# A graph layer on one core: a re-ordered prologue, the short superblock first, and gathered items at other ticks

## The chip, the core and the metric

The kernel runs on one core of a Trainium2 chip. The metric is device time in microseconds (us), the median of several runs. In the profile the engines are PE (TensorE), DVE (VectorE), ACT (ScalarE), POOL (GpSimd) and SP (SyncE); PEld is TensorE's weight load.

## The reference

For 6250 nodes and 106250 edges, sorted by their target node `dst`:

```python
h = relu(layernorm(x))                       # 6250 x 128
agg_src  = segment_sum(h[src], dst)
agg_edge = segment_sum(edge_attr, dst)
out = x + relu(concat([h, agg_src, agg_edge], axis=1) @ W.T + b)
```

Everything is 128 features wide; h is kept as a high and a low float16 part (`h16`), so that their sum is near float32.

## The kernel before

Edges are cut into 69 batches of 1536 and a tail. The sum of edge features is made batch by batch. An **edge item** loads a batch (SP), builds one-hot matrices of the targets (DVE), sums by twelve float32 matmuls (PE, L1164), copies the result (ACT, `copy_item`), places it by a second one-hot matmul (PE, `place_item`), and adds it to `agg` at a node read from a register (DVE, `add_item`, whose `base_of` loads four bases at a time from `base_i`).

The sum of h[src] is made in two ways. For the last 25 full batches and the tail there are **gathered items**: GpSimd fetches the rows of h from `h_dram` by twelve indirect DMAs for each item (batches 44 to 68, so gathered item number 23 is item 67), three items deep, and PE sums them by 24 float16 matmuls (L1179). For the first 44 batches, and for their nodes, it goes by **counting**: nodes are taken in 804 groups of 5; of each group's edges a window of 128 is fetched from `dst` and `src` (`win_d`, `win_s`), made into a key and a lane for each edge, and for each pair of groups two matmuls of one-hot matrices (`hot`) count how often each node of h occurs. ACT copies each count to `counts` (line 695). 48 groups are a superblock; when its counts are there, 98 matmuls with h16 give the sum for its 240 nodes (`sum_counts`, L1203), and DVE adds it (`add_sums`). 804 is 16 superblocks of 48 and a last one of 36.

All is ordered by hand in **ticks**. A tick `t` below 402 counts one pair; `ITEM_AT`, `SUM_AT`, `SUM_ADD_AT`, `FINAL_AT` say what else each engine does in tick t. Items begin at tick 26, two ticks after the first superblock's last pair. Gathered items stand at ticks 28, 43, 58, ... 367, 382, 398, the tail's at 403. The final products (`final_products`, L1222 to L1224) of four node tiles follow when all their sums are added; the last one is begun ahead (`last_products_ahead`).

The **prologue** comes before tick 0. DVE compares each group's first node with the first target of every 128 edges (`find_tiles`, seven compares), PE sums that (`index_tiles` takes it), POOL fetches the seven `near` tiles, DVE finds each group's first edge in them (`find_starts`, to `start_i`), and POOL fetches the windows. In the same queues run the seven chunks of h: DVE `statistics` and `scales`, ACT `deviation` (square root), `normalize`, `high_part`, DVE `low_part`, SP the store to `h_dram`, for which all gathers of h wait (`s_store`). `make_keys(0)`, `turn_keys(0)` and `turn_lanes(0)` make the first 128 groups' keys. PE turns h (`turn_h`, ten half chunks before tick 0, four later), the src rows for the gathers' indices, and the weights. `rel_of_rows` makes, from the dst rows, each edge's place within its batch; `turn_rel` turns it at tick 12.

## Time and profile before

| | |
|---|---|
| median of 3 runs | 491.38 us (491.24 to 496.51) |
| the profiled execution | 493.72 us, its span 491.9 us |
| PE busy | 426.4 us, 87% |
| DVE, ACT, POOL busy | 350.6, 302.1, 347.5 us |
| POOL's gathers of h | 300, 314.7 us |

The span in 40 slices of 12.3 us; a digit is the busy share in tenths, PEclk is TensorE's granted clock:

```profile
PE   1005777799899999999999999999999999998995
DVE  6994767797876877677777767777778678766611
ACT  8859874366875676466655755666567456664510
POOL 2647688777777877777777777777777777777700
PEclk9999958799999999999999999999999999999999
GB/s 233 207 218 174 83 43 134 143 167 200 181 210 225 197 209 213 216 221 192 234 202 202 196 207 246 215 183 229 214 203 233 174 259 200 226 193 152 57 49 29
```

PE is busy nearly all the time from the ninth slice on; before that are the prologue and the first ticks. A group's row gives the count, busy us, mean ns of one, and the engine's idle time before it with what ended it. A POOL share of 7 in every slice is the issue of one gather after another.

### The profile page before, as it was taken

The page shows a single profiled execution, that of the slowest core. Times are in us where ns is not written, and L with a number is a line of the kernel's source. Part 1 is how long each engine was busy: PE and PEld are TensorE (multiplying, and loading weights), DVE is VectorE, ACT ScalarE, POOL GpSimd, SP SyncE. Part 2 cuts the span into 40 slices and gives each one's busy share as a digit, 9 for nine tenths or more (in the row PEclk, how much of TensorE's full clock was granted, in tenths as well). Part 3 has the DMA queues.
Part 4 walks back from the last instruction along what each step waited for, and adds up shares of the span by engine and source line. Part 5 has one row for each costly group of instructions (what it writes and reads, how often), then busy time and mean ns, then how long its engine had stood idle before and what let it go on. Part 6 is the DMA issues. An engine that isn't in the chain of part 4 may idle for free.

```text
span 491.9 us, 14023 instructions
## 1 busy us (share of the span) xinstructions
PE 426.4 (87%) x5370; PEld 351.6 (71%) x5370; DVE 350.6 (71%) x941; ACT 302.1 (61%) x597; POOL 347.5 (71%) x340
## 2 busy tenths in 40 slices
PE   1005777799899999999999999999999999998995
PEld 1005535578688878887887788878887888887894
DVE  6994767797876877677777767777778678766611
ACT  8859874366875676466655755666567456664510
POOL 2647688777777877777777777777777777777700
PEclk9999958799999999999999999999999999999999
DMA  9876314456667676776776768767777686765211
GB/s 233 207 218 174 83 43 134 143 167 200 181 210 225 197 209 213 216 221 192 234 202 202 196 207 246 215 183 229 214 203 233 174 259 200 226 193 152 57 49 29
DMA packets 74555, 90.61 MB, mean 184 GB/s; under 512 B 7719, under 2 KB 69224, under 8 KB 74487
## 3 DMA queue, kind: packets, MB, share of 16 engines
q1 hardware_dynamic: 63767, 68.47, 46.2%
q0 software_dynamic: 10720, 21.20, 16.3%
q8 instruction: 46, 0.75, 0.6%
q14 instruction: 22, 0.18, 0.1%
HBM read 83.24 MB, written 6.40 MB: 182 GB/s over the span
## 4 chain that ended last, share of the span: by engine, by line
PE 68%; POOL 9%; DVE 8%; issue 5%; ACT 5%; DMA 3%; DVEq 1%; SPq 0%; ACTq 0%
PE bank L1203 27%; PE bank L1248 16%; PE bank L1164 10%; POOL gathered L550 8%; PE bank L1192 4%; PE bank L1222 2%; PE bank L1224 2%; PE bank L1179 2%; PE bank L1223 2%; ACT hx L625 2%; DVE hot L954 2%; ACT counts L695 2%; DMA counts<-in_dst,at_tile_i 1%; POOL counts L550 1%; PE bank L1129 1%
## 5 line engine op out<-in xcount | busy, mean ns | idle before, releaser
L550 POOL DMA_INDIRECT gathered<-h_dram,idx x300 | 314.7, 1049 | 92.4 <-issue 92.1
L695 ACT CAST counts<-bank 128x490 f16<-128x490 f32 x402 | 228.1, 575 | 97.6 <-PE bank L1248 87.5
L1203 PE MATMUL bank<-counts,h 128*128 128x240 f16 (+1 forms) x1666 | 223.9, 265 | 0.0
L1203 PEld LDWEIGHTS bank<-counts,h 128*128 128x128 f16 x1666 | 160.0, 97 | 14.8
L1248 PE MATMUL bank<-hot 128*128 128x245 f16 x804 | 157.7, 279 | 14.8 <-DVE hot L960 7.3
L954 DVE TENSOR_TENSOR hot<-key,iota_key 128x980 f16<-128x980 f16 x201 | 133.5, 664 | 34.1 <-PE bank L1248 31.9
L1248 PEld LDWEIGHTS bank<-hot 128*128 128x128 f16 x804 | 69.1, 101 | 48.2 <-issue 24.4
L960 DVE TENSOR_TENSOR hot<-lane,iota_lane 128x512 f16<-128x512 f16 x201 | 84.4, 420 | 0.0
L941 DVE TENSOR_TENSOR agg<-agg,bank 128x104 f32 x96 | 25.0, 261 | 64.1 <-PE bank L1192 52.8
L687 ACT COPY part<-bank 128x128 f32<-128x128 f32 x96 | 25.4, 265 | 66.8 <-PE bank L1164 46.0
L1164 PE MATMUL bank<-edge_rows,onehot 128*32 128x128 f32 x1662 | 61.6, 281 | 0.0
L1164 PEld LDWEIGHTS bank<-edge_rows,onehot 128*32 128x32 f32 x1662 | 42.4, 111 | 13.6 <-issue 12.6
L1192 PE MATMUL bank<-place,part 128*128 128x104 f32 x188 | 36.8, 278 | 3.5 <-issue 2.7
L890 DVE TENSOR_TENSOR onehot<-rel,iota 128x384 f32<-128x384 f32 x69 | 38.3, 555 | 0.0
L1192 PEld LDWEIGHTS bank<-place,part 128*128 128x128 f32 x188 | 28.6, 192 | 8.2 <-issue 4.3
L915 DVE TENSOR_TENSOR place<-iota,shift_in 128x104 f32<-128x104 f32 x94 | 24.4, 260 | 0.0
L625 ACT ACTIVATE hx<-hx,shift,rstd 128x128 f32<-128x128 f32 x49 | 19.5, 479 | 7.6 <-DVE shift L784 7.6
L972 DVE TENSOR_TENSOR bank<-bank,b_all 128x512 f32<-128x512 f32 (+2 forms) x13 | 8.4, 648 | 22.1 <-PE bank L1224 22.1
L1135 PE MATMUL bank<-ident,counts 25*128 25x25 f32 x12 | 1.6, 286 | 24.6 <-POOL counts L569 24.6
L1224 PE MATMUL bank<-wT,agg 128*128 128x128 f32 x98 | 18.9, 276 | 0.6 <-DVE counts L976 0.6
L1135 PEld LDWEIGHTS bank<-ident,counts 25*128 25x128 f32 x12 | 1.4, 205 | 24.7 <-POOL counts L569 24.7
L1222 PE MATMUL bank<-wT,hx 128*128 128x128 f32 x94 | 18.8, 282 | 0.0
(140 smaller groups left out, 279.3 us busy)
## 6 DMA issues: line engine op xcount, KB each, us to landing
edge_rows<-in_edge_attr SPq DMA_DIRECT2D x69, 768.0 KB
gathered<-h_dram,idx POOLq DMA_INDIRECT x300
x_ring<-in_x SPq DMA_DIRECT2D x11, 256.0 KB
result<-x_ring SPq DMA_DIRECT2D x11, 256.0 KB, 2.5
hx<-in_x SPq DMA_DIRECT2D x6, 448.0 KB, 6.8
h_dram<-h SPq DMA_DIRECT2D x6, 448.0 KB
agg<-in_dst SPq DMA_DIRECT2D x1, 414.0 KB
gathered<-in_dst SPq DMA_DIRECT2D x1, 384.0 KB
```

The lines of the kernel that those rows point to most:

```text
L550: pool.indirect_dma_start(out=dest, out_offset=None, in_=table, in_offset=bass.IndirectOffsetOnAxis(ap=index, axis=0)).then_inc(done, 16)
L625: last = nc.scalar.activation(hx[:, t, :], hx[:, t, :], ACT.Identity, bias=shift[:, t:t + 1], scale=rstd[:, t:t + 1])
L695: nc.scalar.copy(counts[s % 2][:, :, 2 * GN * n:2 * GN * (n + 1)], cnt[t % 2][:, 0:2 * KEYW].rearrange("p (n a) -> p a n", a=TILES)).then_ ...
L890: nc.vector.tensor_tensor(onehot[:, e % 2, :, :], rel[:, :, i:i + 1].broadcast_to([P, JK, W1]), iota[:, 0:W1].unsqueeze(1).broadcast_to([P ...
L954: nc.vector.tensor_tensor(hot[:, m % 2, :, 0:KEYW, :], key[:, m * HB:(m + 1) * HB].rearrange("p (q g) -> p q g", g=2).unsqueeze(2).broadca ...
L960: nc.vector.tensor_tensor(hot[:, m % 2, :, KEYW:KEYW + P, :], lane[:, m * HB:(m + 1) * HB].rearrange("p (q g) -> p q g", g=2).unsqueeze(2) ...
L1164: last = nc.tensor.matmul(sum1[n % 2][W1 * j:W1 * (j + 1), 0:P], onehot[0:rows_, e % 2, j * KK + k, :], edge_rows[0:rows_, e % 2, j, k, :] ...
L1192: nc.tensor.matmul(placed_sum[:, 0:W2], part[0:rows_, n % 2, :], to, start=True, stop=True).then_inc(s_i2, 1)
L1203: last = nc.tensor.matmul(sums[s % 2][:, 0:SB_SIZE[s] * GN], h16[:, n // 2, n % 2, :], counts[s % 2][:, n // 2, 0:SB_SIZE[s] * GN], start= ...
L1222: nc.tensor.matmul(o, hx[:, t, :], wT[:, 0, :], start=True, stop=False)
L1224: last = nc.tensor.matmul(o, agg[:, 1, t * P:(t + 1) * P], wT[:, 1, :], start=False, stop=(n != NQ - 1 or t == q1 - 1))
L1248: last = nc.tensor.matmul(cnt[t % 2][:, g * KEYW:(g + 1) * KEYW], hot[:, m % 2, q, KEYW:KEYW + P, g], hot[:, m % 2, q, 0:KEYW, g], start=T ...
```

## The change

- The superblock of 36 groups is now the first, not the last. `superblock(t)` and `SB_END` replace the division by its size; items begin at tick 20, and the last superblock's 98 sum matmuls of 240 columns are spread over ticks 403 to 408. Node tiles are cut at tile 29 in place of 30; four finals, not three, use banks of their own.
- Gathered items stand at ticks 26, 41, 57, ... 367, 383, 399, and 403.
- Prologue on DVE: `iota_key` first; `find_tiles` in two parts around `statistics(0)` and `scales(0)`; `find_starts` in two parts (four and three columns) ahead of low parts 1 and later; low parts 1 and 2 in chunks 4 and 5's turns, 3 to 5 after all chunks, then `make_keys(0)`, then low part 6. On POOL the windows' gathers wait for each part, and the cast of the dst rows is gone (DVE reads the integers). On PE and ACT the keys and lanes are turned and copied before the src rows, the weights and most of h.
- The batches' first nodes (`base_i`) are loaded from `dst` by a DMA of 69 single words, in place of a matmul and a copy (`take_bases`). The register loads of the bases lose their bounds check.
- `rel_of_rows` is split and moves from tick 6 to ticks 3 and 5, its turn from 12 to 8. The keys of rounds 1 and 2 are made at ticks 24 to 48 in eight steps, three ticks apart; checks of the inputs move from ticks 28 to 72 to ticks 56 to 78, the clearing of agg's middle from 66 to 80.

```diff
     TURN_AT = {2 * n: TURNED_EARLY + n for n in range(2 * CHUNKS - TURNED_EARLY)}
-    CLEAR_AT = {66: 0, 70: 1, 74: 2, 78: 3}
+    CLEAR_AT = {80: 0, 82: 1, 84: 2, 86: 3}
+    KEYS_AT = {24: (1, 0), 27: (1, 1), 30: (1, 2), 33: (1, 3), 39: (2, 0), 42: (2, 1), 45: (2, 2), 48: (2, 3)}
...
+
+    SB_SIZE = [GROUPS - (NSB - 1) * SBG] + [SBG] * (NSB - 1)
+    SB_GROUP = [sum(SB_SIZE[:s]) for s in range(NSB + 1)]
...
-    LAST_TILE = (NSB - 1) * SBN // P
+    LAST_TILE = SB_GROUP[NSB - 1] * GN // P
...
-    FIRST_ITEM = SBP + 2
+    FIRST_ITEM = SB_END[0] + 2
     ITEM_AT = {}
     for g in range(GATHERS):
-        ITEM_AT[FIRST_ITEM + 2 + (PAIRS - FIRST_ITEM - 6) * g // (GATHERS - 1)] = ("g", COUNT_BATCHES + g)
+        ITEM_AT[FIRST_ITEM + 6 + (PAIRS - FIRST_ITEM - 9) * g // (GATHERS - 1)] = ("g", COUNT_BATCHES + g)
...
-        first = SBP * (s + 1) + 2
-        ticks = range(first, min(first + SBP - 3, PAIRS)) if s < NSB - 1 else range(PAIRS + 1, PAIRS + 3)
+        ticks = range(SB_END[s] + 2, min(SB_END[s + 1] - 1, PAIRS)) if s < NSB - 1 else range(PAIRS + 1, PAIRS + 7)
         for n, t in enumerate(ticks):
             SUM_AT[t] = (s, n * SUMS // len(ticks), (n + 1) * SUMS // len(ticks))
-        SUM_ADD_AT[min(SBP * (s + 2) + 1, PAIRS + 1) if s < NSB - 1 else PAIRS + 4] = s
+        SUM_ADD_AT[min(SB_END[s + 1] + 1, PAIRS + 1) if s < NSB - 1 else max(ticks) + 1] = s
...
+            sp.dma_start(base_i[0:1, 0:FULL], at(dst, 0, [[edges, 1], [BATCH, FULL]]), allow_slow_non_contiguous=True).then_inc(s_base, 16)
             sp.dma_start(rows_i[0:FULL, :], dst[0:FULL * BATCH].rearrange("(n e) -> n e", e=BATCH)).then_inc(s_dst, 16)
...
-            pool.wait_ge(s_start, 1)
             for c in range(GCH):
                 rest = int(c > 0)
+                pool.wait_ge(s_start, 1 if c < EARLY_CHUNKS else 2)
                 gather(win_d[:, c, :], from_dst, start_i[:, c:c + 1], s_wind[rest])
                 gather(win_s[:, c, :], from_src, start_i[:, c:c + 1], s_wins[rest])
-                if c == 0:
-                    pool.wait_ge(s_dst, 16)
-                    pool.tensor_copy(rows[0:FULL, :], rows_i[0:FULL, :]).then_inc(s_rowsf, 1)
+                if c == EARLY_CHUNKS - 1:
                     pool.wait_ge(s_src, 16)
                     pool.tensor_copy(srcs[0:GATHERS, :], srcs_i[0:GATHERS, :]).then_inc(s_srcf, 1)
 
...
+            float_lanes(0)
+            for k in range(2):
+                copy_turned_h(k)
+            copy_lanes(0, cnt[1], 0)
             copy_idx()
-            for k in range(4):
-                copy_turned_h(k)
-            float_lanes(0)
-            for k in range(4, 6):
-                copy_turned_h(k)
-            copy_lanes(0, half[1], 3 * P)
-            for k in range(6, TURNED_EARLY):
+            for k in range(2, TURNED_EARLY):
                 copy_turned_h(k)
...
+            def first_of_tiles():
                 dve.wait_ge(s_first, 32)
                 then(nc.vector.tensor_copy(firsts[:, :], first_tiles[:, :, 0]))
-                for c in range(FTC):
+
+            def find_tiles(c0, c1):
+
+                for c in range(c0, c1):
                     last = nc.vector.tensor_scalar(later[:, c, :], group5, firsts[:, c:c + 1], None, ALU.is_gt)
-                last.then_inc(s_later, 1)
+                if c1 == FTC:
+                    last.then_inc(s_later, 1)
 
             def index_tiles():
                 dve.wait_ge(s_tile, 1)
...
                 for j in range(J):
-                    r = rows[0:FULL, j * SPAN:(j + 1) * SPAN]
-                    nc.vector.tensor_scalar(r, r, lo[0:FULL, j:j + 1], None, ALU.subtract)
+                    span = slice(j * SPAN, (j + 1) * SPAN)
+                    last = nc.vector.tensor_scalar(rows[0:FULL, span], rows_i[0:FULL, span], lo[0:FULL, j:j + 1], None, ALU.subtract)
+                then(last)
+
+            def shift_of_rows():
                 then(nc.vector.tensor_tensor(spread[0:FULL, :].rearrange("n (j w) -> n j w", j=J),
                                              lo[0:FULL, :].unsqueeze(2).broadcast_to([FULL, J, W1]),
...
                                                op0=ALU.max, op1=ALU.subtract).then_inc(s_lo, 1)
 
-            def find_starts():
-                for c in range(GCH):
+            def find_starts(c0, c1):
+
+                for c in range(c0, c1):
                     dve.wait_ge(s_near[c], 16)
                     last = nc.vector.tensor_scalar(near_lt[:, c, :], near[:, c, :], first_node[:, c:c + 1], None, ALU.is_lt)
                 then(last)
-                then(nc.vector.tensor_reduce(within[:, :], near_lt, AX, ALU.add))
-                then(nc.vector.scalar_tensor_tensor(out=start[:, :], in0=at_tile[:, :], scalar=float(P), in1=within[:, :],
-                                                    op0=ALU.mult, op1=ALU.add))
-                then(nc.vector.tensor_scalar(start[:, :], start[:, :], float(edges - P), None, ALU.min))
-                nc.vector.tensor_copy(start_i[:, :], start[:, :]).then_inc(s_start, 1)
-                nc.vector.tensor_scalar(limit[:, :], start[:, :], -1.0, float(COUNTED), ALU.mult, ALU.add)
+                then(nc.vector.tensor_reduce(within[:, c0:c1], near_lt[:, c0:c1, :], AX, ALU.add))
+                then(nc.vector.scalar_tensor_tensor(out=start[:, c0:c1], in0=at_tile[:, c0:c1], scalar=float(P),
+                                                    in1=within[:, c0:c1], op0=ALU.mult, op1=ALU.add))
+                then(nc.vector.tensor_scalar(start[:, c0:c1], start[:, c0:c1], float(edges - P), None, ALU.min))
+                nc.vector.tensor_copy(start_i[:, c0:c1], start[:, c0:c1]).then_inc(s_start, 1)
+                if c1 == GCH:
+                    nc.vector.tensor_scalar(limit[:, :], start[:, :], -1.0, float(COUNTED), ALU.mult, ALU.add)
 
             def make_keys(r, part):
 
...
-                                                                      max_val=nodes - 1)
+                                                                      max_val=nodes - 1, skip_runtime_bounds_check_because="dst holds nodes, from 0 to nodes - 1")
                     for k in range(n):
...
 
-            find_tiles()
+            nc.vector.tensor_copy(iota_key[:, :, :], iota[:, 0:KEYW].unsqueeze(2).broadcast_to([P, KEYW, 2]))
+            first_of_tiles()
+            find_tiles(0, 4)
             statistics(0)
+            scales(0)
+            find_tiles(4, FTC)
+            statistics(1)
             index_tiles()
-            scales(0)
-            statistics(1)
-            nc.vector.tensor_copy(iota_key[:, :, :], iota[:, 0:KEYW].unsqueeze(2).broadcast_to([P, KEYW, 2]))
             for c in range(1, CHUNKS):
+                scales(c)
                 if c + 1 < CHUNKS:
                     statistics(c + 1)
-                scales(c)
-                low_part(c - 1)
+                if c == 1:
+                    low_part(0)
+                if c == 2:
+                    find_starts(0, EARLY_CHUNKS)
                 if c == 3:
-                    find_starts()
-            low_part(CHUNKS - 1)
+                    find_starts(EARLY_CHUNKS, GCH)
+                if c == 4:
+                    low_part(1)
+                if c == 5:
+                    low_part(2)
+            for c in range(3, CHUNKS - 1):
+                low_part(c)
             for part in range(4):
                 make_keys(0, part)
+            low_part(CHUNKS - 1)
             copy_keys(0)
             dve.wait_ge(s_keyc, 2)
             group_keys(0)
...
-                    dve.wait_ge(s_basec, 1)
+                if t == 5:
+                    shift_of_rows()
+                if t == FIRST_ITEM - 2:
+                    dve.wait_ge(s_base, 16)
+                    dve.wait_ge(s_relc, 3)
                     dve.wait_ge(s_clear, 4)
-                if t == 28:
+                if t in KEYS_AT:
+                    make_keys(*KEYS_AT[t])
+                if t == 36:
+                    copy_keys(1)
...
-                pe.wait_ge(s_keyc, 2)
+                pe.wait_ge(s_wT, 1)
                 by_jk = rows[0:FULL, :].rearrange("n (j p k) -> n j k p", j=J, k=KK)
...
                     nc.tensor.transpose(turned_rel(jk), by_jk[:, jk // KK, jk % KK, :], ident[0:FULL, 0:FULL])
-                nc.tensor.transpose(turned[1][:, 5 * FULL:6 * FULL], spread[0:FULL, :], ident[0:FULL, 0:FULL])
-                nc.tensor.matmul(turned[1][0:1, 6 * FULL:7 * FULL], lo[0:FULL, 0:1], ident[0:FULL, 0:FULL], start=True,
-                                 stop=True).then_inc(s_relT, 1)
+                nc.tensor.transpose(turned[1][:, 5 * FULL:6 * FULL], spread[0:FULL, :], ident[0:FULL, 0:FULL]).then_inc(s_relT, 1)
 
             def turn_h(k):
                 c, (t0, t1) = k // 2, HALVES[k % 2]
...
 
+            for k in range(3):
+                turn_h(k)
+            pe.wait_ge(s_tilei, 1)
+            turn_keys(0)
+            turn_lanes(0, cnt[1], 0)
+
             pe.wait_ge(s_srcf, 1)
             by_jk = srcs[0:GATHERS, :].rearrange("n (j p k) -> n j k p", j=J, k=KK)
             for jk in range(JK):
                 last = nc.tensor.transpose(half[1][:, c * P:(c + 1) * P], w_sb[:, c, :], ident[:, :])
             last.then_inc(s_wTp, 1)
 
-            for k in range(6):
-                turn_h(k)
-            pe.wait_ge(s_wT, 1)
-            turn_lanes(0, half[1], 3 * P)
-            pe.wait_ge(s_tilei, 1)
-            turn_keys(0)
-            for k in range(6, TURNED_EARLY):
+            for k in range(3, TURNED_EARLY):
                 turn_h(k)
 
             def sum_edges(i):
...
```

DVE in the prologue, around `find_starts` (`near_lt` and `near` lie in `counts`); first before:

```order
L790 SCALAR_TENSOR_TENSOR h<-hx,h 128x7x128
L773 BN_STATS stats<-hx 128x6 x7
L776 BN_AGGR mv<-stats 128x2 x7
L783 RECIPROCAL rstd<-std 128x7
L784 SCALAR_TENSOR_TENSOR shift<-mv,rstd 128x7
L790 SCALAR_TENSOR_TENSOR h<-hx,h 128x7x128
L796 TENSOR_SCALAR counts<-counts,first_node 128x128 x7
L798 TENSOR_REDUCE within<-counts 128x7
L799 SCALAR_TENSOR_TENSOR start<-at_tile,within 128x7
L801 TENSOR_SCALAR start<-start 128x7
L802 CAST start_i<-start 128x7
L803 TENSOR_SCALAR limit<-start 128x7
L773 BN_STATS stats<-hx 128x6 x7
```

and of the change:

```order
L796 SCALAR_TENSOR_TENSOR h<-hx,h 128x7x128
L789 RECIPROCAL rstd<-std 128x7
L790 SCALAR_TENSOR_TENSOR shift<-mv,rstd 128x7
L779 BN_STATS stats<-hx 128x6 x7
L782 BN_AGGR mv<-stats 128x2 x7
L803 TENSOR_SCALAR counts<-counts,first_node 128x128 x4
L805 TENSOR_REDUCE within<-counts 128x4
L806 SCALAR_TENSOR_TENSOR start<-at_tile,within 128x4
L808 TENSOR_SCALAR start<-start 128x4
L809 CAST start_i<-start 128x4
L789 RECIPROCAL rstd<-std 128x7
L790 SCALAR_TENSOR_TENSOR shift<-mv,rstd 128x7
```

`find_starts` stood between chunk 3's scales and chunk 4's statistics, all seven columns at once. Now its first four columns are ahead of chunk 3's scales, and no low part is near it.

DVE at the end of the prologue, where `agg` holds the windows' keys; before:

```order
L783 RECIPROCAL rstd<-std 128x7
L784 SCALAR_TENSOR_TENSOR shift<-mv,rstd 128x7
L790 SCALAR_TENSOR_TENSOR h<-hx,h 128x7x128 x2
L812 TENSOR_SCALAR agg<-agg 128x128
L813 TENSOR_SCALAR agg<-agg 128x128
L819 TENSOR_TENSOR agg<-agg,first_node 128x128
L821 SCALAR_TENSOR_TENSOR agg<-agg 128x128
L825 TENSOR_SCALAR agg<-agg 128x128
L830 CAST key<-bank 128x128
```

and of the change:

```order
L789 RECIPROCAL rstd<-std 128x7
L790 SCALAR_TENSOR_TENSOR shift<-mv,rstd 128x7
L796 SCALAR_TENSOR_TENSOR h<-hx,h 128x7x128 x3
L820 TENSOR_SCALAR agg<-agg 128x128
L821 TENSOR_SCALAR agg<-agg 128x128
L827 TENSOR_TENSOR agg<-agg,first_node 128x128
L829 SCALAR_TENSOR_TENSOR agg<-agg 128x128
L833 TENSOR_SCALAR agg<-agg 128x128
L796 SCALAR_TENSOR_TENSOR h<-hx,h 128x7x128
L838 CAST key<-bank 128x128
```

Low part 6 stood ahead of the five key steps and is now behind them, with low parts 3 to 5 ahead of them.

PE from the first tile search to tick 0's first pair (`counts` holds src rows and weights, `agg` keys and lanes); before:

```order
L1094 MATMUL bank<-ones,h 128x1 x49
L1135 MATMUL bank<-ident,counts 128x25 x12
L1141 MATMUL bank<-ident,counts 128x128 x3
L1129 MATMUL bank<-ident,hx 128x128 x21
L1109 MATMUL bank<-ident,agg 128x128
L1102 MATMUL bank<-ident,agg 128x128
L1129 MATMUL bank<-ident,hx 128x128 x14
L1248 MATMUL bank<-hot 128x245 x2
```

and of the change:

```order
L1113 MATMUL bank<-ones,h 128x1 x49
L1146 MATMUL bank<-ident,hx 128x128 x11
L1121 MATMUL bank<-ident,agg 128x128
L1128 MATMUL bank<-ident,agg 128x128
L1158 MATMUL bank<-ident,counts 128x25 x12
L1164 MATMUL bank<-ident,counts 128x128 x3
L1146 MATMUL bank<-ident,hx 128x128 x24
L1264 MATMUL bank<-hot 128x245 x2
```

The keys and lanes have moved ahead of the src rows and the weights; 24 transposes of h, where 14 stood, are now between them and the first pair.

## Rows read from the trace of the kernel before

**Rows 1.** The chain of waits, 440 to 460 us (start us, us, what).

```profile
442.97 4.48 DMA gathered<-h_dram,idx
448.85 0.84 PE bank L1164 x24
```

**Rows 2.** The page's costliest groups, the gathers of h.

```profile
L550 POOL DMA_INDIRECT gathered<-h_dram,idx x300 | 314.7, 1049 | 92.4 <-issue 92.1
```

**Rows 3.** Who waited for whom, 60 to 492 us (total us, times, longest us).

```profile
PE bank L1179 <- DMA gathered<-h_dram,idx: 1.5, 2, 1.2
```

**Rows 4.** GpSimd's timeline (start us, us, engine line op, xcount, idle before).

```profile
50.94 1.05 POOL L550 DMA_INDIRECT agg<-in_src,start_i  x1 [0.30 <-issue]
53.26 0.94 POOL L550 DMA_INDIRECT gathered<-h_dram,idx  x1 [1.27 <-issue]
...
61.28 2.68 POOL L550 DMA_INDIRECT gathered<-h_dram,idx  x1 [0.30 <-issue]
...
378.13 0.94 POOL L550 DMA_INDIRECT gathered<-h_dram,idx  x1 [0.30 <-issue]
```

**Rows 5.** Busy time, 300 to 400 us: PE, PEld, DVE, ACT, POOL, clock.

```profile
300.00:400.00 100.00, 98.97 (x1326) 83.08 (x1324) 75.58 (x187) 63.22 (x125) 77.02 (x76) 1.00 0.72 217
```

**Rows 6.** TensorE's timeline, gathered item 19.

```profile
383.11 0.52 PE L1179 MATMUL bank<-gathered,onehot 128*32 128x128 f16 x24
```

**Rows 7.** Timelines of VectorE and SyncE, end of the prologue.

```profile
46.01 1.09 DVE L790 SCALAR_TENSOR_TENSOR h<-hx,h 128x896 f16<-128x896 f32 x1 [2.58 <-ACT h L633]
...
47.53 0.40 SPq L494 DMA_DIRECT2D h_dram<-h  x1
...
48.06 0.23 DVE L825 TENSOR_SCALAR agg<-agg 128x128 f32<-128x128 f32 x1
```

**Rows 8.** Timelines of VectorE, GpSimd, ScalarE, 5 to 35 us.

```profile
5.48 4.26 DVE L741 TENSOR_SCALAR h<-gathered,firsts 128x896 f16<-128x896 f32 x7
13.28 1.15 POOL L550 DMA_INDIRECT counts<-in_dst,at_tile_i  x1 [9.93 <-DVE at_tile_i L747]
28.72 0.29 DVE L796 TENSOR_SCALAR counts<-counts,first_node 128x128 f32<-128x128 int32 x1 [0.49 <-DMA counts<-in_dst,at_tile_i]
30.57 0.17 DVE L802 CAST start_i<-start 128x7 int32<-128x7 f32 x1
33.05 1.66 DVE L784 SCALAR_TENSOR_TENSOR shift<-mv,rstd 128x7 f32<-128x7 f32 x1
33.20 1.48 POOL L567 CAST agg<-agg 69x1536 f32<-69x1536 int32 x1
34.75 2.80 ACT L625 ACTIVATE hx<-hx,shift,rstd 128x128 f32<-128x128 f32 x7 [5.09 <-DVE shift L784]
```

**Rows 9.** DMA issues by line, the prologue's gathers (median us to landing).

```profile
counts<-in_dst,at_tile_i POOLq DMA_INDIRECT x7, 7.0
agg<-in_dst,start_i POOLq DMA_INDIRECT x7, 3.7
```

**Rows 10.** TensorE's timeline, 37 to 53 us.

```profile
37.08 1.56 PE L1135 MATMUL bank<-ident,counts 25*128 25x25 f32 x12 [24.59 <-POOL counts L569]
...
49.94 3.13 PE L1129 MATMUL bank<-ident,hx 128*128 128x128 f32 x14
```

**Rows 11.** ScalarE's timeline, the count copies of ticks 0, 20 and 26.

```profile
53.50 0.57 ACT L695 CAST counts<-bank 128x490 f16<-128x490 f32 x1
...
70.67 1.05 ACT L695 CAST counts<-bank 128x490 f16<-128x490 f32 x2 [0.27 <-PE bank L1248]
...
74.81 0.57 ACT L695 CAST counts<-bank 128x490 f16<-128x490 f32 x1 [0.44 <-PE bank L1248]
```

**Rows 12.** VectorE's timeline, an add behind a register load.

```profile
85.26 0.26 DVE L941 TENSOR_TENSOR agg<-agg,bank 128x104 f32 x1 [1.74 <-issue]
```

**Rows 13.** The chain of waits, sums of two superblocks (240 and 180 columns).

```profile
457.25 0.61 PE bank L1203 x6
...
477.38 3.90 PE bank L1203 x49
```

84 lines of the change are left out of this document (37 added, 47 removed).

## The prediction

> **What bounds the kernel now.** I read the chain of waits first, then the costliest groups and who waited for whom, then the timelines of single engines. The chain is TensorE's nearly everywhere, but for the last 52 us before 447 it is GpSimd's: one indirect gather after another, until the last one of item 67's rows (gathered item number 23, counted from 0) starts at 442.97 and its data are there 4.48 us later, at 447.45 [rows 1]. GpSimd's 300 such gathers are 314.7 us busy, 1.049 each, and nearly all of its 92.4 us of idle time before them is issue, 0.30 each [rows 2]. In the waits TensorE stands before gathered rows only twice, 1.5 us in all [rows 3]. So the gathers run without a pause from 53.26 [rows 4]: 442.97 is the 288th of them, and (442.97 - 53.26) / 287 = 1.358 us each, 16.3 us for an item of twelve. TensorE needs an item every 15.4 ticks. Between 300 and 400 it is busy 98.97 of 100 us [rows 5], and it comes to gathered item 19 at 383.11 [rows 6], whose last gather started at 378.13 [rows 4] and so landed at about 382.6: 0.5 us of slack. **Two chains of nearly equal length**: TensorE's work, and GpSimd's gathers from their start. A gain in TensorE's early ticks alone is lost at the next late item.
>
> **When can the gathers start?** They wait for all of h to be stored. The last low part runs 46.01 to 47.10 on VectorE, the last store is issued 47.53, and GpSimd, free at 51.99 [rows 4], starts at 53.26: 6.16 us after that low part [rows 7]. So I follow the prologue.
>
> First edges. Two inserted steps (statistics and scales of chunk 0, 2.4 us, and some wait for ScalarE's square root) now split the seven compares of 0.61 us [rows 8], so the first near gather moves from 13.28 to about 16.5 (bounds 15.7 and 17.5). Its fourth is issued 3.9 later, at 20.4, and lands 7.0 later by the near gathers' own median, or 3.7 later by the window gathers' [rows 9]: 27.4 or 24.1. I take 27.4, since the same edge loads are in flight then. Reduction and three small steps took 28.72 to 30.74 for seven columns [rows 8]; for four I take 1.5: first starts at 28.9, 1.8 earlier.
>
> ScalarE's row. Before, chunk 4's normalization waited 5.09 us, to 34.75, because find_starts, statistics and a blocked shift stood in VectorE's queue: 30.74 to 33.05 is limit, statistics and reciprocal, and the shift then took 1.66 [rows 8]. Now chunk 3 is the one that waits, to about 29.2; chunk 4 follows after statistics, the other three columns (1.8) and scales, at 29.2 + 2.3 + 1.8 = 33.3, 1.45 ahead of before. Chunks 5 and 6 follow at 3.8 each, as low parts 1 and 2 are now put there: ScalarE ends about 1.3 earlier.
>
> That shift is a good row for a rule. It ended at 34.71, GpSimd's cast of the dst rows at 34.68, while the start_i cast, on as small a tile, takes 0.17 [rows 8]. The change deletes that cast on GpSimd, so I count 1.5 of the shift gone; the cast of the src rows stays, at about 39 now, and if it held one step as long (1.5), the start below would gain nothing: I take 0. The Trainium skill, "SBUF — State Buffer" (section "SBUF: two separate sides"), says VectorE and GpSimd share a port pair by an exclusive lock, also for a VectorE operation with two SBUF inputs against a GpSimd one that reads SBUF; the row agrees. By that rule the remaining cast does hold such a step if one meets it, and the sum would be 0.8 less of a gain.
>
> End of the prologue. Low parts 3, 4 and 5 now stand together (3 x 1.09), then the key steps (1.2: from 47.10 to 48.29 [rows 7]), then low part 6. From chunk 6's scales at 40.7: 44.0, 45.2, 46.3 (before 47.10). Keys are ready at 45.2 against 48.3, but TensorE must then still do keys and lanes, twelve small turns (1.56), three weights, and 24 transposes at 3.13 / 14 = 0.22 us each [rows 10]: 45.3 + 0.6 + 1.6 + 0.7 + 5.3 = 53.5. Earlier keys give no earlier first tick (52.9 before). The windows end earlier (start 1.8 earlier, one 1.48 cast fewer), GpSimd is free at about 48.7, and that hides behind the store. **Gather start: 46.3 + 6.16 = 52.5**, gain 0.8; bounds are the key steps' and windows' end, 49.9, and 56 (rival C).
>
> **The ticks.** Tick 0's copy is at 53.5, tick 20's at 70.67, tick 26's at 74.81 [rows 11]. rel_of_rows moves from tick 6 to 3 and 5, the turn from 12 to 8: same work, earlier; I leave tick 20 at 70.8. Sums and items now begin at tick 20, 4.0 us before; six more counted pairs follow (6 x 0.22), net 2.7. The spans' checks and the keys of later rounds are spread. The register loads lose their bounds check: one of them made VectorE sit 1.74 us in issue [rows 12] while TensorE had nothing; some 23 loads of up to 1.3 saved, mostly beside TensorE work, perhaps 3 to 5 us on the path between ticks 20 and 60. TensorE would be 6 to 9 us ahead. All of it ends in waits for gathered rows: the items keep about their ticks (26 to 399 against 28 to 398), at 15.54 ticks apart.
>
> The new base load is 69 single words on the SP queue; it is needed at tick 18, some 50 us later, which hides it. Without that cover its landing would stand before the first add. The cast of iota_key, now ahead of everything, hides in VectorE's wait for the first load; were that load there already, it would push every step behind it by its own length. The clearing of agg's middle and the checks of spans move to ticks 56 to 86, where TensorE is the later engine; without that they would hold VectorE for some us, as now before tick 40.
>
> **After item 23.** It is at tick 383 (before 382). TensorE's work behind it: one edge item less (0.84 + 0.2 [rows 1]), one pair less (0.22), sums 178 x 0.61/6 = 18.1 against 98 x 0.61/6 + 98 x 3.90/49 = 17.8 [rows 13]; the last superblock is now a full one. Finals are 13 tiles in both. Sum -0.9, and 0.2 back for a last final of three tiles: -0.7. The route by item 24 (15.3 us later, then 29 us of work with ten final tiles, the last sums and the tail) gives the same within 0.3.
>
> **Sum**: start -0.8, tail -0.7, and -0.8 for GpSimd's pace: gathers take 0.94 at best and 1.049 in the mean, the worst, 2.68, lies in tick 10's burst [rows 4] of one-hot building after rel_of_rows; that burst is now split. Bounds for this term: -3 (an early pace like the late one) and +2 (TensorE's quicker ticks pack VectorE denser). Together -2.3: on the profiled execution's 493.72 us (span 491.9) 491.4, and on the median 491.38, which is 2.3 below that execution, **489.1**.
>
> **Rivals.** A (0.55) is the above, 487 to 491.5.
> B (0.13): near gathers land in 3.7, everything up to the last low part is 2 to 3 earlier, start at 50.3: 487.0. For: fewer stores in flight at that time. Against: all seven took about 7.0 [rows 9].
> C (0.12), slower: three stores of 448 KB now go out within 3 us, with low part 6's right behind. If the last waits for them, at 2.0 us each (448 KB at 234 GB/s, the fastest of the page's 40 slices), the gathers start as late as 56 and it ends at 493.0. It decides from a store landing 1.5 us later than forecast. Against: the queue was also busy in 47 to 53 before.
> D (0.08): gathers slow down; the excess over 0.94 is (1.049 - 0.94) x 300 = 33 us [rows 2], and 10% more is +3.3: 492.4. By the same page's port rule this is what denser VectorE operations with two inputs do.
> E (0.12): GpSimd is no bound (its pace improves by 2% or more, as ticks are calmer), and TensorE's lead of 6 to 9 stays: 482.5 to 485.
>
> The change not doing what it says: keys earlier without an earlier tick 0 is already in A.
>
> **Numbers.** 1% (4.9 us) is what I take as telling a change from none. Range 483.5 to 493.5: it takes in B, C and D, and of E the upper half; left out are the rest of E and the edges, less than 2 in 10. Faster by over 1%: E, half of B, a little of A, 0.23. Slower by over 1%: the far end of C, 0.04. Rest 0.73.
>
> **What would show it.** First gather of h at 52.5 (50.3 in B, over 54 in C); tick 0's copy near 53.9; TensorE at gathered items from the fifth or so waiting for DMA, 5 to 9 us in total, against 1.5; GpSimd still without any wait for TensorE; item 23's rows at about 446. It is wrong if TensorE still waits only once or twice, or if the first gather is more than 2 us from 52.5.

## The result, and the profile after

The changed kernel takes **500.57 us** (median of 4, 497.49 to 501.84) against 491.77 for the kernel before (4 runs beside it): ratio 1.0155, 95% interval 1.0115 to 1.0195, 8.8 us slower by the medians. Forecast were 489.1 us, in a range of 483.5 to 493.5, and most likely no change that can be told. The profiled execution took 497.49 us, with a span of 495.7, and is the quickest of the four.

The page of the changed kernel: the slices, the chain by engine, and the group of the gathers.

```profile
PE   0401879997999999999999998999999999999995
POOL 2548577787777777777777777777778777778700
PEclk9999959999999999999999999999999999999999
...
POOL 39%; PE 37%; issue 13%; DVE 5%; ACT 2%; DMA 2%; DVEq 0%
...
L559 POOL DMA_INDIRECT gathered<-h_dram,idx x300 | 317.0, 1057 | 96.2 <-issue 96.2
L700 ACT CAST counts<-bank 128x490 f16<-128x490 f32 x402 | 228.2, 574 | 92.0 <-PE bank L1264 84.4
```

The chain by engine before:

```profile
PE 68%; POOL 9%; DVE 8%; issue 5%; ACT 5%; DMA 3%; DVEq 1%; SPq 0%; ACTq 0%
```

TensorE is busy earlier, yet GpSimd's share of the chain goes from 9% to 39%. The share says who came last, not how late: in e5 below, which is as fast as the kernel before, it is 59%. The gathers cost 1.057 each against 1.049 [rows 2]. Who TensorE waited for from 54 us to gathered item 24 (total us, times, longest):

```profile
PE bank L1264 <- DVE hot L968: 10.3, 15, 2.2
PE bank L1264 <- ACT counts L700: 6.5, 16, 0.8
PE bank L1196 <- DMA gathered<-h_dram,idx: 3.3, 5, 1.0
```

And before, in the same stretch, for VectorE's one-hots:

```profile
PE bank L1248 <- DVE hot L960: 7.3, 7, 3.5
```

Before, two waits for gathered rows cost 1.5 us in all [rows 3]. TensorE's early lead was real: the count copy of tick 50 began at 101.47 against 108.69. By tick 100 2.6 us of it were left (157.48 against 160.12), by tick 200 nothing (263.6 against 263.4). From 100 us on the waits for one-hots are 7.4 us, where they were 1.5.

Now GpSimd at its start and at the last gather of item 24, and SyncE's store (start, duration, what, idle before):

```profile
49.47 1.25 POOL L559 DMA_INDIRECT agg<-in_src,start_i  x1 [0.30 <-issue]
55.82 1.03 POOL L559 DMA_INDIRECT gathered<-h_dram,idx  x1 [5.10 <-issue]
...
462.98 0.94 POOL L559 DMA_INDIRECT gathered<-h_dram,idx  x1 [0.30 <-issue]
464.23 2.08 POOL L559 DMA_INDIRECT gathered<-h_dram,tail_s  x1 [0.30 <-issue]
...
48.52 1.20 SPq L503 DMA_DIRECT2D h_dram<-h  x1
```

The first gather of h starts at 55.82, 2.56 us after that of before [rows 4], and the 300th ends at 463.92 against 459.11. VectorE ahead of it:

```profile
40.20 2.33 DVE L796 SCALAR_TENSOR_TENSOR h<-hx,h 128x896 f16<-128x896 f32 x1
42.76 3.09 DVE L796 SCALAR_TENSOR_TENSOR h<-hx,h 128x896 f16<-128x896 f32 x3
46.95 1.14 DVE L796 SCALAR_TENSOR_TENSOR h<-hx,h 128x896 f16<-128x896 f32 x1
```

Low part 6 ends at 48.09 (47.10 in [rows 7]); from there to the first gather it is 7.73 us, not 6.16.

**A sum that holds for every run below.** In each profile the gaps between the 300 gathers add up to 91.1 us, none over 0.32: after the first, no gap is longer than an issue takes. The shortest gather is 0.94. So the last gather of item 24 ends at the first gather's start + 300 x 0.94 + 91.1 + what the gathers take above 0.94, their **excess** (the page's busy time of the group less 282.0). For the kernel after: 55.82 + 373.1 + 35.0 = 463.9. Before: 53.26 + 373.1 + 32.7 = 459.1. The span then ends 31.8 later (32.8 before). The expectations below give an excess 0.3 to 0.4 lower, as they add up rounded gathers. What comes after the 300th gather is not fixed: where TensorE reaches item 24 late anyway, a longer excess makes it shorter (e16).

| run | median us | first gather | excess, profiled | 300th ends | to the end |
|---|---|---|---|---|---|
| before | 491.8 | 53.26 | 32.7 | 459.11 | 32.8 |
| after | 500.6 | 55.82 | 35.0 | 463.92 | 31.8 |
| e1 | 496.5 | 56.42 | 32.1 | 461.62 | 31.7 |
| e2 | 498.7 | 52.01 | 41.5 | 466.66 | 32.0 |
| e3 | 501.3 | 55.70 | 34.8 | 463.67 | 33.9 |
| e4 | 501.2 | 54.99 | 38.3 | 466.45 | 31.8 |
| e5 | 491.0 | 51.85 | 31.3 | 456.32 | 33.0 |
| e6 | 478.6 | 54.75 | 7.7 | 435.56 | 40.7 |
| e7 | 498.6 | 55.40 | 33.2 | 461.77 | 35.5 |
| e8 | 494.1 | 52.46 | 32.3 | 457.92 | 32.5 |
| e9 | 499.7 | 55.62 | 36.7 | 465.48 | 32.9 |
| e10 | 495.4 | 55.36 | 32.8 | 461.30 | 31.9 |
| e11 | 494.5 | 55.45 | 32.1 | 460.70 | 31.8 |
| e12 | 493.7 | 52.08 | 34.3 | 459.47 | 31.8 |
| e13 | 500.4 | 55.76 | 35.9 | 464.73 | 32.7 |
| e14 | 496.1 | 55.44 | 34.0 | 462.61 | 32.1 |
| e15 | 501.5 | 51.89 | 43.1 | 468.14 | 31.6 |
| e16 | 489.7 | 51.91 | 35.6 | 460.63 | 28.7 |
| e17 | 498.9 | 55.66 | 35.7 | 464.48 | 32.2 |
| e18 | 492.3 | 52.33 | 37.7 | 463.16 | 27.8 |

Medians are of the timed runs, the other columns of one profiled execution, so a small difference between two values of excess shows nothing by itself: the four executions of the changed kernel lie 4.4 us apart. Of e18's twelve executions two belong to the slow state, and its median is that of the other ten. By the medians the usual excess is about 38.1 in the changed kernel and 30.8 before (estimates: 500.57 less 1.79 outside the span, less 55.82, 373.1 and 31.8; 491.77 less 1.79, 53.26, 373.1 and 32.8): the profiled execution was the quickest of the four after, and lay above the median before.

### The profile page after: what moved, and what is told of

Its sections match the earlier page's. It is cut to its first block, busy times and chain, and to the rows that moved or that the text cites. A ratio compares the mean times of both kernels' runs of the same rounds, so it can differ in the third digit from the quotient of the medians.

```text
span 495.7 us, 13834 instructions
## 1 busy us (share of the span) xinstructions
PE 424.6 (86%) x5368; PEld 349.2 (70%) x5368; DVE 349.8 (71%) x944; ACT 302.3 (61%) x597; POOL 348.3 (70%) x339
## 4 chain that ended last, share of the span: by engine, by line
POOL 39%; PE 37%; issue 13%; DVE 5%; ACT 2%; DMA 2%; DVEq 0%
POOL gathered L559 36%; PE bank L1219 15%; PE bank L1264 8%; PE bank L1181 5%; PE bank L1209 2%; POOL agg L559 2%; PE bank L1238 2%; DMA counts<-in_dst,at_tile_i 2%; PE bank L1240 2%; ACT agg L607 1%; PE bank L1239 1%; PE bank L1196 1%; DVE hot L962 1%; DMA gathered<-h_dram,idx 1%; POOL counts L559 1%
## 5 line engine op out<-in xcount | busy, mean ns | idle before, releaser
L1264 PE MATMUL bank<-hot 128*128 128x245 f16 x804 | 156.7, 278 | 17.4 <-DVE hot L968 10.3
L1264 PEld LDWEIGHTS bank<-hot 128*128 128x128 f16 x804 | 67.8, 101 | 51.0 <-DVE hot L968 23.6
L898 DVE TENSOR_TENSOR onehot<-rel,iota 128x384 f32<-128x384 f32 x69 | 38.1, 552 | 0.0
L980 DVE TENSOR_TENSOR bank<-bank,b_all 128x512 f32<-128x512 f32 (+1 forms) x13 | 8.3, 638 | 31.5 <-PE bank L1240 31.5
L1121 PE MATMUL bank<-ident,agg 128*128 128x128 f32 x7 | 1.4, 297 | 26.6 <-DVE agg L833 26.6
```

The lines of the kernel that those rows point to most:

```text
L898: nc.vector.tensor_tensor(onehot[:, e % 2, :, :], rel[:, :, i:i + 1].broadcast_to([P, JK, W1]), iota[:, 0:W1].unsqueeze(1).broadcast_to([P ...
L1264: last = nc.tensor.matmul(cnt[t % 2][:, g * KEYW:(g + 1) * KEYW], hot[:, m % 2, q, KEYW:KEYW + P, g], hot[:, m % 2, q, 0:KEYW, g], start=T ...
```

## The experiments

**e1, before with late gathers.** One line added to GpSimd ahead of its gathers of h:

```diff
+            pool.wait_ge(s_cntc, 4)
```

> The kernel before with one thing changed: GpSimd's first gather of h rows also waits for the fourth count copy of ScalarE (tick 3), which in the profile of before ended at 56.3 us, so that the gathers start some 3.0 us later (53.26 -> about 56.3) and nothing else moves. Theory G (the chain of gathers on GpSimd, from its start to the last item, sets the end of both kernels, nearly one for one): +2 to +3 us on 491.4. Theory T (TensorE sets the end: it was 99% busy from 150 us on in before, and a later gather start is taken up while the first items lie in the ring): 0 to +1 us. If G holds, 2.6 us of the 8.8 us that the change lost are explained by its later start (55.82 us).

496.46 us, ratio 1.009 (1.0061 to 1.0119), some 4.4 us for 3.16 of delay; the interval is 3.0 to 5.9 us, so the delay itself lies in it. The start of the gathers sets the end in the kernel before as well: theory G, and more than I had given it.

**e2, after with the old prologue.** VectorE's order before the keys put back (`find_starts` in both parts at c == 3, `low_part(c - 1)` in each step, keys last).

> The changed kernel with VectorE's order of the prologue put back to that of before (edges of the groups found in one part after chunk 3's low part, each chunk's low part in the same step, keys last); ticks, spacing and superblocks stay as changed. Theory G: the h gathers start at 53 to 54 us again instead of 55.8, because the stores of h are spread again and the last low part ends about 1 us sooner, and the time falls by 2 to 3 us, to about 498. Rival S (the loss is in the schedule of the ticks, not in the prologue): no more than 1 us is won, about 500. Rival D (the start of the first pair counts, which comes later because the windows are gathered late): slower than the changed kernel.

498.66, ratio 1.0122 (1.0078 to 1.0167). The gathers start at 52.01, 3.8 us earlier, and only 1.9 us come of it, and the intervals of the two ratios overlap. The excess of this profile is 41.5 (about 39.6 by the median). Putting the prologue back alone doesn't repair the kernel.

**e3, after with the short superblock last.**

```diff
-    SB_SIZE = [GROUPS - (NSB - 1) * SBG] + [SBG] * (NSB - 1)
+    SB_SIZE = [SBG] * (NSB - 1) + [GROUPS - (NSB - 1) * SBG]
...
```

> The changed kernel with the superblock of 36 groups put last again (its sums in 2 ticks behind the last pair, the finals at 402, 404, 406, 407 and the first item at the same tick as in the changed kernel). Theory tail: in the changed kernel 28.9 us lie between the first product of gathered item 24 and the end, in before 24.9, since a full superblock, two more adds and a 4-tile store now stand behind the last pair; so this one wins 2 to 4 us, about 497. Rival G (gathers alone set the end, the tail is cover for the last items): within 1 us of the changed kernel, 500.5. The mean gather should stay at 1.05 us in either.

501.25, ratio 1.0177 (1.0137 to 1.0218): nothing, as rival G had it. The tail after item 24 does shrink (24.3 us from its product to the end, against 28.9), but TensorE comes to item 24 at 473.27 instead of 466.84, with more of the sums ahead of it.

**e4, after with low part 6 ahead of the keys.**

```diff
+            for c in range(3, CHUNKS):
+                low_part(c)
             for part in range(4):
                 make_keys(0, part)
-            low_part(CHUNKS - 1)
```

> The changed kernel with the low part of the last chunk moved ahead of the four key parts of the first superblocks (1.3 us of VectorE), all else kept. Theory G: the last store of h leaves 1.2 us sooner, the gathers start at 54.6 instead of 55.8 us, the time falls by about 1.2 us; the keys come 1.1 us later, so that the first pair goes from 54.3 to 55.4 us, which costs nothing if GpSimd is the bound. Theory T: no gain, or 1 us slower, as TensorE's start moves. Rival Q (the stores, bunched behind one another in the queues, decide the start, not the low part's end): start stays within 0.4 us of 55.8, no change in time.

501.20, ratio 1.0177 (1.0133 to 1.0222). The low part ends at 46.93, 1.16 sooner, the gathers start 0.83 sooner, 8.06 after it; the time doesn't move. Most of this is not the edit's. In this profile the near tiles landed sooner, and the first starts were there at 29.30 in place of 30.14, 0.84 sooner. The last low part waited for ScalarE's high part of chunk 6:

```profile
45.84 1.09 DVE L796 SCALAR_TENSOR_TENSOR h<-hx,h 128x896 f16<-128x896 f32 x1 [0.85 <-ACT h L640]
```

So ScalarE's row, and not the keys, sets the last low part: in the changed kernel it begins 0.29 us after that high part. The edit could win 0.3 us, and of the start it won nothing, by rival Q's mechanism.

In e5, where the stores are spread and the low part ends at 45.84, the lag from there to the first gather is 6.01. In the ten profiles that keep the new prologue whole (after, e3, e6, e7, e9, e10, e11, e13, e14, e17) it is 7.69 to 7.78. In the changed kernel the core's DMAs moved 265 to 329 GB/s from 44 to 52 us (stretches of 2 us), in e5 173 to 199 from 44 to 50 and 82 then. So bunched stores cost some 1.7 us of start, the later low part 2.25 (48.09 against 45.84).

**e5, old ticks and old prologue.** The changed code with before's order and before's table of ticks:

```diff
-    CLEAR_AT = {80: 0, 82: 1, 84: 2, 86: 3}
+    CLEAR_AT = {66: 0, 70: 1, 74: 2, 78: 3}
-        ITEM_AT[FIRST_ITEM + 6 + (PAIRS - FIRST_ITEM - 9) * g // (GATHERS - 1)] = ("g", COUNT_BATCHES + g)
+        ITEM_AT[FIRST_ITEM + 2 + (PAIRS - FIRST_ITEM - 6) * g // (GATHERS - 1)] = ("g", COUNT_BATCHES + g)
...
```

> The changed kernel with both the prologue order and the whole table of ticks put back to before's (short superblock last, first item at tick 26, gathered items at 28, 43, 58, ..., keys, checks, clears at before's ticks); what is left of the change is the load of the bases by DMA, the spans found from the integers without GpSimd's cast, the row starts without bounds check and TensorE's new order of the first transposes. Theory tables (what is lost lies in the ticks and the spacing, which let the gathers meet more of VectorE's f16 one-hots and run TensorE into them): the gathers start near 52 us as in the run with the old prologue, their mean is back at 1.05 us, and the time is 490 to 492. Rival small edits (the loss came with the edits left in): 496 or more. Rival start (GpSimd's start decides one for one even here): 490.5 = 491.8 - 1.3.

490.97, ratio **0.9968** (0.9945 to 0.9990): a little faster than before, as theory tables had it. The small edits are innocent. The whole loss, 9.6 us, lies in the prologue's order and in the table of ticks.

**e6, after with narrow one-hots.**

```diff
+                NK = KEYW if m < 2 else 4
-                    hot[:, m % 2, :, 0:KEYW, :],
+                    hot[:, m % 2, :, 0:NK, :],
...
```

> The changed kernel with VectorE's f16 one-hots of the groups (key and lane, 201 of each) cut to 4 columns of their 245 and 128 from the third on (the rest of the tile keeps old values, so the counts are not computed; every wait, matrix product, copy and gather stays). Theory port (a gather that starts while VectorE runs one of its f16 one-hots is held until that operation ends; over the run that makes up most of the 35 us by which the 300 gathers exceed 0.94 us each): the excess falls to 5 to 15 us, the last gather of item 24 ends at 435 to 445 instead of 464, and the time is that of TensorE, 480 to 486. Rival memory (the gathers' excess comes from DMA traffic or their queue): the mean stays at 1.05 to 1.07 us and the time at 495 to 501.

478.59, ratio 0.9731 (0.9690 to 0.9772). This kernel leaves out most of the one-hots of keys and lanes and so doesn't compute the counts; everything else is done. The page's group of the gathers and who TensorE waited for in it:

```profile
L559 POOL DMA_INDIRECT gathered<-h_dram,idx x300 | 289.7, 966 | 96.2 <-issue 95.3
...
PE bank L1266 <- ACT counts L700: 6.4, 16, 1.0
PE bank L1266 <- DVE hot L970: 1.5, 6, 0.3
```

0.966 each against 1.057, excess 7.7, and TensorE is 81% of the chain. That VectorE's one-hots slow the gathers is shown: theory port. With them nearly gone TensorE's work alone takes 478.6.

How it looks in the changed kernel, GpSimd first and VectorE below:

```profile
371.62 1.25 POOL L559 DMA_INDIRECT gathered<-h_dram,idx  x1 [0.31 <-issue]
373.18 0.94 POOL L559 DMA_INDIRECT gathered<-h_dram,idx  x1 [0.30 <-issue]
374.42 1.15 POOL L559 DMA_INDIRECT gathered<-h_dram,idx  x1 [0.30 <-issue]
...
371.39 0.66 DVE L962 TENSOR_TENSOR hot<-key,iota_key 128x980 f16<-128x980 f16 x1
371.97 0.42 DVE L968 TENSOR_TENSOR hot<-lane,iota_lane 128x512 f16<-128x512 f16 x1
372.76 0.27 DVE L949 TENSOR_TENSOR agg<-agg,bank 128x104 f32 x1 [0.37 <-PE bank L1209]
373.13 0.41 DVE L955 TENSOR_TENSOR agg<-agg,bank 128x240 f32<-128x240 f32 x1
...
374.35 0.42 DVE L968 TENSOR_TENSOR hot<-lane,iota_lane 128x512 f16<-128x512 f16 x1
```

The gather that starts 0.23 us into a key one-hot takes 1.25; the one that starts beside an add from PSUM takes 0.94. Over fourteen profiles (before, after, e1 to e5, e9 to e14, e16), by what VectorE was in at the gather's start, mean excess of one gather in us; the rarer cases are left out:

| VectorE was in | gathers | excess |
|---|---|---|
| nothing | 1110 | 0.004 |
| key one-hot, 128x980 f16 | 1331 | 0.223 |
| lane one-hot, 128x512 f16 | 609 | 0.099 |
| item one-hot, 128x384 f32 | 314 | 0.206 |
| place one-hot, 128x104 f32 | 113 | 0.035 |
| add to agg from PSUM, 128x104 | 231 | 0.004 |
| finals with one operand in PSUM, 128x512 | 139 | 0.004 |

What goes with a hold is a VectorE operation with **two operands in SBUF**, the more the longer it is; with one in PSUM there is none. When the gather starts counts too: over these and e17 and e18 it lost 0.36 us if it began in the first 0.3 us of a key one-hot (790 gathers), 0.14 from 0.3 to 0.5 (351), 0.01 later (396). The Trainium skill, "SBUF — State Buffer" (section "Who interferes with whom"), says that such an operation contends with a GpSimd one that reads SBUF, and the table agrees; the same section infers that a `tensor_tensor` leaves descriptor writing alone. Here the issue of an indirect gather is held, 0.22 us for each that began in a key one-hot; whether its descriptor writing is held or its read of the index tile, no run separates.

**e7 and e8, key one-hots in two halves**, in the kernel after and before:

```diff
+                for q in range(2):
+                    nc.vector.tensor_tensor(
+                        hot[:, m % 2, q, 0:KEYW, :],
```

> The changed kernel with each key one-hot of a quad (128x980 f16, 0.66 us) made in two halves of 128x490. Theory port: a gather can pass between the halves and is held at most half as long, the excess of the 300 gathers falls by 5 to 12 us and the time with it, to 490 to 496; VectorE pays some 0.06 to 0.1 us more per quad, 12 to 20 us in all, beside the chain. Rival VectorE (its added time reaches TensorE, which waits for hot already): 500 or slower. Rival none: holds are by the share of f16 time, which stays, so no change, 500.5.

498.62, ratio 1.0122 (1.0091 to 1.0153): 1.9 us faster, and none of the three theories was met.

> The kernel before with the same split of the key one-hots. There GpSimd's chain meets TensorE only at items 22 and 23 (their products began 4.0 and 3.6 us after the last gather), TensorE sets the rest. Theory port: 1 to 3 us faster, 489 to 491, as items 22 and 23 come sooner and TensorE's own pace becomes the bound. Rival VectorE: its 12 to 20 us more slow the first 100 us, where TensorE waits for hot, and the time is 493 or more.

494.14, ratio 1.0038 (1.0018 to 1.0057): some 2 us slower than before, as rival VectorE had it. Single holds shorten (gathers over 1.2 us: 60 in the profile after, 23 in e7) but more gathers meet one (62 more between 0.96 and 1.2): excess 33.2 for 35.0, and 32.3 for 32.7. In e7 the way from the 300th gather to the end is 35.5 us in place of 31.8. Where the 1.9 us of e7 come from stays open.

**e9, after with only the checks, keys and clears at the old ticks.**

```diff
-                if t == 56:
+                if t == 28:
                     check_spans()
...
```

> The changed kernel with only the ticks of the keys (24 to 48 back to 36 to 46), the checks (56 to 78 back to 28 to 72), the clears and TensorE's turns of the keys put back; items, superblocks and prologue as changed. Theory checks (the checks now fall where TensorE waits on the first gathered items, and their long reduces hold gathers: gathers 25 to 50 exceeded 0.94 us by 5.4 to 6.0 us in the three changed forms with the new ticks of checks, by 2.7 to 3.6 in the two with the old): 2 to 3 us faster, 498. Theory items (what counts is where the edge and gathered items stand): within 1 us of 500.6.

499.74, ratio 1.0126 (1.0097 to 1.0155): 0.8 us, less than theory checks asked and what theory items gave. Gathers 25 to 50 did go from 5.4 to 3.2 us of excess.

**e10, after with the items at the old ticks.**

```diff
-    FIRST_ITEM = SB_END[0] + 2
+    FIRST_ITEM = 26
-        ITEM_AT[FIRST_ITEM + 6 + (PAIRS - FIRST_ITEM - 9) * g // (GATHERS - 1)] = ...
+        ITEM_AT[FIRST_ITEM + 2 + (PAIRS - FIRST_ITEM - 6) * g // (GATHERS - 1)] = ...
```

> The changed kernel with only the positions of the items put back (first edge item at tick 26 instead of 20, gathered items at 28, 43, ... instead of 26, 41, ...); short superblock first, checks and prologue as changed. Theory items (the items' earlier ticks bring TensorE to its gathered items right as their rows land, with 3 to 5 us between last gather and product, so that from there each hold of a gather is a stop of TensorE and VectorE's one-hots follow in a bunch): 3 to 6 us faster, 495 to 498, and the margin at items 1 to 5 grows to 8 us or more. Theory checks: within 1 us of 500.6.

495.44, ratio 1.0046 (1.0026 to 1.0065): **5.1 us**, as theory items said. Its reason fell, though: the margins at items 1 to 5 (last gather's end to TensorE's first product) stayed at 3.7 to 6.9 us. It isn't TensorE's standing close that costs.

**e11, old ticks with the new prologue.** The opposite half of e5.

> The changed kernel with the whole table of ticks and the superblocks put back, its new prologue kept: it differs from the run of old ticks and old prologue (491.0) by the prologue alone. Gathers start at 55.8 us instead of 51.9. Theory G: with 3.7 us of margin at item 23 in that run, of which some 1.4 are free before TensorE has to wait, the 3.9 us cost 2.5 to 4, so 493.5 to 495. Rival prologue (the new prologue is what makes the gathers slow): 498 or more. Rival hidden: 491, TensorE's pace covers it.

494.54, ratio 1.0031 (1.0011 to 1.0051): theory G. The prologue costs 3.6 us here, all of it by the start, 51.85 to 55.45, with the excess nearly the same (31.3 and 32.1).

**e12, e5 with the new ticks of keys, checks and clears.**

> The run of old ticks and old prologue (491.0) with the changed ticks of keys, checks and clears alone. Theory checks: gathers 25 to 50 slow by 2 to 3 us and the time goes to 493 to 495. Theory items: no more than 1 us, 490 to 492; VectorE's work is the same and has TensorE's slack of 10 to 15 us at the first items before it.

493.65, ratio 1.0022 (1.0000 to 1.0045): 2.7 us, and excess up by 3.0, 1.9 of it in gathers 25 to 50. Here theory checks holds. The worst gather, from the profile after, with VectorE's reduce of a check behind it:

```profile
108.47 3.38 POOL L559 DMA_INDIRECT gathered<-h_dram,idx  x1 [0.31 <-issue]
...
108.38 1.74 DVE L845 TENSOR_REDUCE mx<-agg 69x4 f32<-69x1536 f32 x1
110.04 0.66 DVE L962 TENSOR_TENSOR hot<-key,iota_key 128x980 f16<-128x980 f16 x1
```

The reduce reads one operand, so the rule above doesn't cover it. In eleven profiles a gather that began in this reduce took 2.99 to 4.47 us, and there a one-hot with two operands in SBUF stood behind the reduce. Where an add from PSUM stood behind it, such gathers took 0.94 to 1.27 (e5: 0.94), and 0.94 in e6 with its narrow one-hot behind. Since the gather at 108.47 was due to end at 109.41, before the one-hot began, how that one reaches it is open.

**e13 and e14, after with only the gathered items, only the edge items put back.**

```diff
-        ITEM_AT[FIRST_ITEM + 6 + (PAIRS - FIRST_ITEM - 9) * g // (GATHERS - 1)] = ...
+        ITEM_AT[28 + 370 * g // (GATHERS - 1)] = ...
```

> The changed kernel with only the gathered items put back to before's ticks (28, 43, 58, ..., 382, 398); the edge items still begin at tick 20. Of the 5.1 us that putting back all items won (500.6 to 495.4): theory spacing (the gathered items at 26 + 373 g / 24 put TensorE at the gathers' heels): all of it, 495 to 497. Theory edges (the edge items' start and grid, which shift VectorE's one-hots against the gathers and give TensorE 6 ticks' more work ahead of each gathered item): 1 us or less, 499.5 to 501.

500.44, ratio 1.0176 (1.0161 to 1.0191).

```diff
-    FIRST_ITEM = SB_END[0] + 2
+    FIRST_ITEM = 26
```

(with the gathered items kept at 26, 41, ...)

> The changed kernel with only the edge items put back to a first tick of 26, the gathered items at the changed ticks (26, 41, 57, ..., 383, 399). Theory spacing: 499.5 to 501. Theory edges: 495 to 497. If both this and its twin win 2 to 3 us, the pattern of both together decides how gathers and one-hots fall against one another, and neither rule is to blame alone.

496.07, ratio 1.0086 (1.0073 to 1.0100). Theory edges, in both. The gathered items' spacing costs nothing; the edge items' grid, begun at tick 20, costs 4.5 us.

**e15, e5 with slow lane one-hots.**

```diff
-                    iota_lane[:, :, :].unsqueeze(1).broadcast_to([P, 2, P, 2]), ALU.is_equal).then_inc(s_hot, 1)
+                    iota[:, 0:P].unsqueeze(1).unsqueeze(3).broadcast_to([P, 2, P, 2]), ALU.is_equal).then_inc(s_hot, 1)
```

> The run of old ticks and old prologue (491.0) with the lane one-hots comparing against the f32 row of numbers instead of the f16 one (same result). Theory port: an operation with an f32 operand runs slower (an estimate of 0.68 us by the 128x384 f32 one-hot of 0.55 us, against 0.42) and holds no gather, since gathers that began outside the f16 one-hots exceeded 0.94 us by 0.04 to 0.07 us, those inside by 0.17 to 0.20: the 300 gathers' excess falls from 31 to 18 to 25 us. The time falls to 486 to 490 if VectorE's 50 us more lie beside the chain, or rises above 492 if TensorE waits for them. Rival (any VectorE work holds a gather alike): excess 31 or more.

501.54, ratio 1.0186 (1.0166 to 1.0206). Two rows of its page:

```profile
L559 POOL DMA_INDIRECT gathered<-h_dram,idx x300 | 325.1, 1084 | 94.8 <-issue 94.5
...
L968 DVE TENSOR_TENSOR hot<-lane,iota 128x512 f16<-128x512 f16 x201 | 137.9, 686 | 0.0
```

The lane one-hot takes 0.686 against 0.42, and a gather that starts in it exceeds by 0.19 against 0.10. Theory port as I put it, with the fast f16 mode as the cause, is refuted: two operands in SBUF hold a gather in f32 too, for as long as they last.

**e16, e5 with the gathered items 14 to 24 up to 4 ticks later.**

```diff
-        ITEM_AT[FIRST_ITEM + 2 + (PAIRS - FIRST_ITEM - 6) * g // (GATHERS - 1)] = ...
+        ITEM_AT[28 + 370 * g // (GATHERS - 1) + (4 * max(0, g - 13) // 9 if g < 24 else 1)] = ...
```

> The run of old ticks and old prologue (491.0) with the gathered items 14 to 24 up to 4 ticks later (275 ... 371, 386, 399). There items 22 and 23 began 3.9 and 3.7 us after their last gather, item 24 8.3 us. Theory G: TensorE's two waits for rows (2.1 us in all) go, 0.5 to 1.5 us faster, 489.5 to 490.5. Rival pattern (the new ticks change how gathers meet one-hots, by up to 5 us as between the two item tables so far): anything from 489 to 495, with the gathers' excess moved from 31 us by as much.

489.74, ratio **0.9957** (0.9936 to 0.9979), the fastest that computes the result. From e5 it can't be told apart by the intervals. The time is what theory G gave, its mechanism isn't: TensorE's waits for rows did not go (2.6 us against 2.1), the excess rose by 4.3, and the way from the 300th gather to the end fell by 4.3, from 33.0 to 28.7. In e5 TensorE came to item 24 8.3 us after its last gather, here 4.6: it had that much room for a later gather.

**e17 and e18, every item on an odd tick**, in the changed kernel and in e16:

```diff
+        t |= 1
         while t in ITEM_AT:
-            t += 1
+            t += 2
...
```

> The changed kernel with every item on an odd tick (edge items 21, 25, 31, 37, ..., gathered items 27, 41, 57, ..., 399), nothing else moved. At an even tick VectorE builds an item's one-hot between the key and the lane one-hots of a quad, at an odd tick by itself; before's edge items stand on 27 even and 43 odd ticks, the changed kernel's on 35 and 35. Theory parity (an item's one-hot inside the quad's makes one long stretch of VectorE work with two operands from SBUF, and gathers that start in it are held; that is what the edge items' new grid costs): 2 to 4 us faster than 500.6, gathers' excess down to 31 to 34 us. Rival start tick (what counts is that edge items begin at tick 20, however they are laid out, so that TensorE stands at the gathers' heels earlier and stays there): 499.5 or more.

498.92, ratio 1.0135 (1.0107 to 1.0163): 1.6 us, with an excess of 35.7, between the two theories.

> The run of late items (old ticks and old prologue, gathered items 14 to 24 up to 4 ticks later, 489.7 us) with every item on an odd tick. Theory parity: the gathers' excess falls below the 35.3 us seen there by 2 to 5 us and the time to 487 to 489, TensorE's own pace permitting. Rival start tick: no change, 489 to 491.

492.3 (487.58 to 493.35), ratio 0.9978 (0.9948 to 1.0008): slower than e16 by 2.6 in the medians, with intervals that overlap, and an excess of 37.7, where theory parity asked for less. Parity isn't the cause of the 5 us.

## Why the prediction was wrong, by its steps

**What bounds the kernel.** Two chains of nearly equal length: right. No gap between GpSimd's gathers was longer than 0.32 us in any profile.

**Near gathers, first starts, ScalarE's row.** The first near gather: 16.55 (forecast 16.5). The fourth was issued at 20.77 and landed at 28.50, 7.73 later (7.0 taken), and VectorE stood 5.5 us in all before the four:

```profile
28.53 0.29 DVE L803 TENSOR_SCALAR counts<-counts,first_node 128x128 f32<-128x128 int32 x1 [1.22 <-DMA counts<-in_dst,at_tile_i]
...
29.97 0.17 DVE L809 CAST start_i<-start 128x4 int32<-128x4 f32 x1
```

First starts at 30.14, the end of that cast, against 28.9, chunk 3 normalized from 30.48 against 29.2, chunk 4 from 34.76 against 33.3, which is before's 34.75 [rows 8]: the 1.45 us of gain was not there.

**The remaining cast.** I took 0 for a step held by GpSimd's cast of the src rows. The cast ran 40.10 to 41.58, and low part 2, which starts at 40.20, took 2.33 in place of 1.09. Behind it ScalarE waited for the scales of chunk 6:

```profile
40.10 1.48 POOL L576 CAST counts<-counts 25x1536 f32<-25x1536 int32 x1
42.88 2.80 ACT L632 ACTIVATE hx<-hx,shift,rstd 128x128 f32<-128x128 f32 x7 [0.56 <-DVE shift L790]
45.71 0.95 ACT L640 ACTIVATE h<-hx 128x896 f16<-128x896 f32 x1
```

Of the 1.24 us some 0.8 reached the last low part (an estimate: that wait of 0.56, and the 0.29 from the high part's end at 46.66 to 46.95). The Trainium skill's rule named in the prediction ("SBUF — State Buffer", section "SBUF: two separate sides") would have had the step right.

**End of the prologue.** Low part 6 ended at 48.09, not 46.3; first gather at 55.82, not 52.5: 1.8 us by the low part and 1.6 by the lag behind it, taken as 6.16 and measured as 7.73. By its own sign (first gather over 2 us from 52.5) the forecast was wrong here. Rival C priced the end of this range (56) and its mechanism, the bunched stores, was there. It had 0.12. Its price of 2.0 us a store took 234 GB/s as the fastest of the page's slices; that is 259, and the stretch with the stores ran at up to 329. This is the step that failed first; e11 gives the worth of the new prologue, 3.6 us.

**The ticks.** Tick 0's copy at 54.96 (53.9 forecast), tick 20's at 71.08 (70.8 forecast); TensorE 7.2 us ahead at tick 50 (6 to 9 forecast), and that lead was lost again, as forecast. But it went less into waits for gathered rows (3.3 us against 1.5; 5 to 9 forecast) than into waits for VectorE's one-hots: 10.3 against 7.3 in all, 7.4 against 1.5 after 100 us. The last gather of item 23 began at 446.14, 3.2 later than before, so that its rows were there at about 450.6 (446 forecast).

**The pace of the gathers**, -0.8 us, bounds -3 and +2: the step that failed most. It came out at +2.3 in the profiled execution and about +7.3 by the medians (38.1 - 30.8, the estimates above). This is rival D with half its mechanism: the hold is by operations with two SBUF operands. But D gave "denser VectorE work" as the cause, and VectorE wasn't denser: its one-hots of keys and lanes were busy 52% of the gathers' stretch in both profiles. What changed is how gathers fell against them. e10 and e14 put 4.5 to 5.1 us on the edge items' grid, e12 up to 2.7 on the checks. I priced the new table of ticks by TensorE's work; that it changes which gathers a one-hot holds stood in the sum only as the bound of +2.

**After item 23.** -0.7; from item 23's first product to the end it is 43.4 us, and was 44.4: right in size. e3 shows the place of the short superblock worth nothing either way.

**Why the range failed**: C and D came together. Against the sum, the start missed by 3.4 us (+2.6 for -0.8), the pace by some 8.1 (+7.3 for -0.8), the tail by -0.3 (-1.0 for -0.7): together some 11, as from -2.3 to +8.8. I had priced each as a case alone with the rest of A's gain kept.

**Open**: why the edge items' grid from tick 20 costs 4 to 5 us of holds. All seven profiles with it at full one-hots and whole keys (after, e2, e3, e4, e9, e13, and e17 from tick 21) have an excess of 34.8 to 41.5; before, e1, e5, e10, e11, e12, e14 have 31.3 to 34.3 with it at 26. e16 and e18, also at 26 but with shifted items, have 35.6 and 37.7. The seven don't have more gathers that begin in a key one-hot (81 to 102 against 84 to 106), but more that are held over 0.1 us (98 to 117 against 92 to 98). What lines them up so is not shown. It isn't the margin (e10, e14), nor parity (e17), nor the amount of VectorE's work.

## What to carry to other kernels

Where one engine issues without a pause and its chain is as long as the bound, write the end as start + count x (shortest + gap) + excess + tail, and ask of each edit what it does to the start and to the excess; here the start was worth about 1 us for 1 us in e1 and e11 and half of that in e2, and a table of ticks written for TensorE moved the time by 5. The tail is not fixed either (e16). Count the VectorE operations with two operands in SBUF that run beside GpSimd's gathers: each gather that starts in one pays, up to a few tenths of a us. And spread the stores for which a chain waits: bunched at the end they cost 1.6 us of start, and the keys moved ahead of the last one won nothing.

## What the runs showed of the hardware

- A gather beside an idle VectorE exceeded the shortest by 0.004 us in 1110 cases; in an operation with two operands in SBUF by 0.04 to 0.22 in the mean, and by 0.36 at its beginning. With the key and lane one-hots cut to 4 columns, 300 gathers took 27 us less.
- Splitting such an operation did not help: about as many us of hold, in smaller pieces.
- Gathers and items fell into step. e11 and e12 start their gathers 3.4 us apart, with the checks at other ticks; yet their margins at items 6 to 12 are 5.5, 4.3, 9.3, 7.3, 4.8, 5.9, 5.1 in both, and at items 18 to 24 7.9, 5.3, 6.7, 6.8, 4.8, 3.6, 7.4. That a start that is won can be given back in such a pattern (e2 kept 1.9 us of 3.8) is a reading and not shown.
